# Windowed attention: P transposed by VectorE, PV on 32x64 array tiles, one loop over all pairs

### Which function is being tuned?

```python
def local_attention(q, k, v):          # 16 heads of 64, windows of 32 queries
    # each window of 32 queries sees 64 keys: the window before it, then its own
    sim = jnp.einsum('bhwie,bhwje->bhwij', bq, bk2) * QK_SCALE
    sim = jnp.where(mask, -jnp.finfo(sim.dtype).max, sim)
    attn = jax.nn.softmax(sim, -1)     # P
    out = jnp.einsum('bhwij,bhwje->bhwie', attn, bv2)   # PV
...
for i in range(6):
    x = attn_layer(shift_tokens(x), Wqkv[i], q_scale[i], k_scale[i], Wo[i]) + x
    x = ffn_layer(shift_tokens(x), ln_g[i], ln_b[i], W1[i], b1[i], W2[i], b2[i]) + x
```

### Which lines change?

VectorE transposes P in 32x32 blocks from SBUF to SBUF. PV becomes two accumulated products per head and window of 32 queries (previous window's values, then own), each with a contraction of 32 on a 32x64 array tile; V is laid out as two copies, one in place (`vo`) and one shifted by 32 tokens (`vp`), with 5 DMAs a pair in place of 18. Window w writes PSUM bank w of four, and the scores take the first two of these same banks. `wo` comes in one DMA a layer. All engines get a new order within a step, the pipeline is one pair less deep, and one loop runs over all 96 steps (6 layers of 16 pairs) with the layer worked out from the step's number; the tables of all layers are made at the start.

```diff
-        gp, tp, sp_, po, zp = ps("gp", 2), ps("tp", 1), ps("simp", 2), ps("po", 2), ps("zp", 1)
+        gp, tp, xp, zp = ps("gp", 2), ps("tp", 1), ps("xp", 4), ps("zp", 1)
-        G, T, SIM, PO, Z = bank[0:2], bank[2], bank[3:5], bank[5:7], bank[7]
+        G, T, SIM, PV, Z = bank[0:2], bank[2], bank[3:5], bank[3:7], bank[7]
...
-            for L in range(DEPTH):
-                layer_frames(L)
-            for f in range(AHEAD):
-                frame(DEPTH * B + f, f, DEPTH)
+            for q in range(-1, AHEAD):
+                frame(q)
+            with eng.Fori(AHEAD, DEPTH * B - 1) as q:
+                frame(q)
+            for q in range(DEPTH * B - 1, DEPTH * B + AHEAD):
+                frame(q)
...
+                sp.dma_start(vo[:, s], v[:, s]).then_inc(vw_in[s], 16)
+                sp.dma_start(vp[WIN:P, s], v[0:P - WIN, s]).then_inc(vw_in[s], 16)
+                if s:
+                    sp.dma_start(vp[0:WIN, 1], v[P - WIN:P, 0]).then_inc(vw_in[1], 16)
...
-            def pt_copy(q, s):
-                act.wait_ge(pturn_done, q * 2 + (s + 1 + CR))
-                act.wait_ge(pv_done, q * 2 + (s + CR))
-                nc.scalar.activation(pT[:].rearrange("p (b c) t -> p b (c t)", b=2), po[:], ACT.Copy).then_inc(pt_copied, 1)
...
-                nc.scalar.activation(oT[:].rearrange("p (b c) t -> p b (c t)", b=2), po[:], ACT.Copy).then_inc(o_copied, 1)
+                nc.scalar.activation(oT[:].rearrange("p c (w j) -> p w c j", j=WIN),
+                                     xp[:, :, 0:PAIRS * WIN].rearrange("p w (c j) -> p w c j", j=WIN), ACT.Copy).then_inc(o_copied, 1)
...
+            def p_turn(q, s):
+                dve.wait_ge(norm_done, q * 2 + (s + 1 + CR))
+                dve.wait_ge(pv_done, q * 2 + (s + CR))
+                nc.vector.transpose(pT[:].rearrange("p a b -> p (a b)"), pr[:, s].rearrange("p c n -> p (c n)")).then_inc(tr_done, 1)
...
-            def p_turn(q, s):
-                pe.wait_ge(norm_done, q * 2 + (s + 1 + CR))
-                pe.wait_ge(o_copied, q * 2 + (s + CR))
+            def outputs(q, s):
+                tile = q * 2 + s
+                pe.wait_ge(vw_in[s], q * VW_PER_TILE[s] + (VW_PER_TILE[s] + CR))
+                pe.wait_ge(tr_done, tile + (1 + CR))
+                pe.sem_inc(pv_begun, 1)
                 for c in range(PAIRS):
-                    last = nc.tensor.transpose(PO[c // 4][:, c % 4 * P:(c % 4 + 1) * P], pr[:, s, c, :], ident[:])
-                last.then_inc(pturn_done, 1)
-
-            def outputs(q, s):
-                pe.wait_ge(vw_in[s], q * VW_PER_TILE[s] + (VW_PER_TILE[s] + CR))
-                pe.wait_ge(pt_copied, q * 2 + (s + 1 + CR))
-                pe.sem_inc(pv_begun, 1)
-                for c in range(4):
-                    for w in range(WINS):
-                        col = slice(c * P + w * WIN, c * P + (w + 1) * WIN)
-                        for g in range(2):
-                            for ab in range(2):
-                                rows, to, pair = slice(ab * DH, (ab + 1) * DH), (g + ab) % 2 * DH, c + 4 * g
-                                last = mm(PO[ab][to:to + DH, col], vw[rows, s, w, pair * DH:(pair + 1) * DH],
-                                          pT[rows, pair, w * WIN:(w + 1) * WIN], start=True, stop=True, skip_group_check=True)
+                    for half, src in enumerate((vp, vo)):
+                        for ab in range(2):
+                            at = ab * CH + c * DH
+                            for w in range(WINS):
+                                rows = slice(w * WIN, (w + 1) * WIN)
+                                last = mm(PV[w][ab * DH:(ab + 1) * DH, c * WIN:(c + 1) * WIN], src[rows, s, at:at + DH],
+                                          pT[rows, 4 * c + 2 * ab + half, :], start=(half == 0), stop=(half == 1), skip_group_check=True)
                 last.then_inc(pv_done, 1)
```

More of the change, by code:

```diff
@@ L29 @@
 KQ = 4
-AHEAD = 3
+AHEAD = 2
+LOADED = 3
+WO_LOADS = 16
 MASKED = -1.0e25
@@ L39 @@
 CR = 4
+FR = CR + NT
 CHUNK_COL = [0, INNER, CH, INNER + CH]
@@ L217, in stream, with has, layer_of, tile_at @@
         def stream(eng, frame):
-            def layer_frames(L):
-                for f in range(AHEAD):
[L222 to L225, removed]
-            for L in range(DEPTH):
-                layer_frames(L)
-            for f in range(AHEAD):
-                frame(DEPTH * B + f, f, DEPTH)
[L232 to L244, removed]
+            for q in range(-1, AHEAD):
[4 more added lines that the diff above has]
+                frame(q)
+        def has(p):
+            return not isinstance(p, int) or 0 <= p < DEPTH * B
+        def layer_of(p):
+            return p // B if isinstance(p, int) else (p >> 4).with_bounds(min_val=0, max_val=DEPTH - 1)
+        def tile_at(p, s):
+            return p % B * TPB + s if isinstance(p, int) else (p & (B - 1)) * TPB + s
         block = ctx.enter_context(nc.Block())
@@ L326, in layer_loads @@
                     load_w2(0)
-                    for f in range(AHEAD):
+                    for f in range(LOADED):
                         bands(q + f, 0)
@@ L453, in ffn_gated, with frame @@
                 nc.gpsimd.tensor_tensor(hm[:, s], ha[:, s], gg[:, s], ALU.mult).then_inc(f_hm, 1)
-            def frame(q, f, L):
-                new, one, two = has(0, f, L), has(1, f, L), has(2, f, L)
+            def frame(q):
+                ahead, new, one, two = (has(q + 1), has(q), has(q - 1), has(q - 2))
                 if one:
+                    rotary_sum(q - 1, 1, 3)
                     rotate(q - 1, 1, 0)
+                if new:
+                    rotary_sum(q, 0, 0)
+                if ahead:
+                    load_x(q + 1, 0)
+                if one:
                     rotate(q - 1, 1, 1)
                 if new:
-                    rotary_sum(q, 0, 0)
+                    rotary_sum(q, 0, 1)
                 if one:
@@ L473, in frame @@
                 if new:
+                    rotary_sum(q, 0, 2)
+                    rotary_sum(q, 0, 3)
                     rotate(q, 0, 1)
[L475 to L479, removed]
                     rotary_sum(q, 1, 0)
@@ L482, in frame @@
                 if two:
-                    ffn_gated(q - 2, 0)
-                    ffn_gated(q - 2, 1)
+                    ffn_residual(q - 2)
+                if one:
+                    normalise(q - 1, 1)
                 if new:
                     rotary_sum(q, 1, 2)
-                    rotary_sum(q, 1, 3)
-                if edge(f, L, 2) and L < DEPTH - 1:
-                    new_tables(L + 1)
+                if two:
+                    ffn_gated(q - 2, 0)
+                if ahead:
+                    load_x(q + 1, 1)
+                if two:
+                    ffn_gated(q - 2, 1)
             pool.wait_ge(b1_out, 16 * DEPTH)
-            nc.gpsimd.memset(vw[:, 0, 0, :], 0.0).then_inc(vw_zero, 1)
-            new_tables(0)
+            nc.gpsimd.memset(vp[0:WIN, 0], 0.0).then_inc(vw_zero, 1)
+            for L in range(DEPTH):
+                new_tables(L)
             pool.wait_ge(x_full, B)
-            pool.sem_inc(xs_begun, 1)
-            nc.gpsimd.tensor_copy(xs[:], x[:, 0, :]).then_inc(xs_ready, 1)
             stream(pool, frame)
@@ L626, in ffn_h_copy, with frame @@
                 nc.scalar.activation(hT[:, s, :], T[:, 0:3 * P], ACT.Copy).then_inc(f_hTc, 1)
-            def frame(q, f, L):
-                new, one, two, three = (has(k, f, L) for k in range(4))
+            def frame(q):
+                ahead, new, one, two = (has(q + 1), has(q), has(q - 1), has(q - 2))
                 if new:
[L631 to L636, removed]
+                    y_copy(q, 1)
                     square(q, 0, 1)
+                if two:
+                    o_copy(q - 2, 1)
                 if one:
                     t_copy(q - 1, 1, 0)
+                if new:
+                    square(q, 0, 2)
+                    square(q, 0, 3)
+                if one:
                     t_copy(q - 1, 1, 1)
                 if new:
-                    square(q, 0, 2)
+                    guess_log(q, 0)
                 if one:
@@ L657, in frame @@
                     ffn_squares(q - 2)
+                if new:
+                    t_copy(q, 0, 0)
+                    t_copy(q, 0, 1)
+                    square(q, 1, 0)
+                    square(q, 1, 1)
                 if one:
                     exps(q - 1, 1)
+                if ahead:
+                    y_copy(q + 1, 0)
                 if new:
-                    t_copy(q, 0, 0)
-                    square(q, 1, 0)
-                    t_copy(q, 0, 1)
+                    t_copy(q, 0, 2)
                 if one:
@@ L682, in frame @@
                     ffn_h_copy(q - 2, 0)
-                if one:
-                    o_copy(q - 1, 1)
+                if new:
+                    guess_log(q, 1)
+                    guess_exp(q, 1)
+                if ahead:
```

(253 more changed lines are left out.)

207 lines of the change are left out of this document (69 added, 138 removed).

### What does the profiler show before the change?

One profiled execution on the slowest core, in us unless ns is written; L12 is line 12 of the kernel. 1 busy time (PEld: TensorE's weight loads), 2 busy tenths in 40 slices (PEclk: granted clock), 3 DMA queues, 4 the chain that ended last, 5 costly groups with the idle time before them and its releaser, 6 DMA issues.

```text
span 3615.9 us, 157969 instructions
## 1 busy us (share of the span) xinstructions
PE 3365.9 (93%) x64546; PEld 2409.6 (67%) x64546; DVE 2702.8 (75%) x3954; ACT 2418.2 (67%) x4545; POOL 2469.9 (68%) x2110
## 2 busy tenths in 40 slices
PE   5558999999999999999999999999999999999996
PEld 3335676766767776677776677776677776677775
DVE  5657777777777777777777777777777777777774
ACT  2336777766677776677776777776677766677774
POOL 1217777777777777777777777777777777677773
PEclk8779999999999999999999999999999999999998
DMA  3002222222222232222222222223222223222221
GB/s 98 12 16 65 57 55 61 58 74 72 57 63 56 55 83 73 57 54 62 58 68 77 59 62 55 59 68 83 56 55 64 55 55 87 60 60 59 55 62 50
DMA packets 148245, 220.22 MB, mean 61 GB/s; under 512 B 31013, under 2 KB 48563, under 8 KB 148025
## 3 DMA queue, kind: packets, MB, share of 16 engines
q1 hardware_dynamic: 148026, 217.08, 22.4%
HBM read 24.01 MB, written 4.21 MB: 8 GB/s over the span
## 4 chain that ended last, share of the span: by engine, by line
PE 84%; DVE 7%; issue 4%; ACT 3%; POOL 1%; DVEq 0%; SPq 0%; DMA 0%; ACTq 0%; POOLq 0%
PE gp L1029 16%; PE po L1080 11%; PE zp L1087 10%; PE gp L1032 9%; PE simp L1059 7%; PE tp L1040 7%; PE po L1067 5%; DVE prod L803 5%; PE gp L1103 4%; PE gp L1106 3%; PE zp L1117 3%; PE tp L1111 2%; PE simp L1052 2%; PE zp L1099 2%; ACT sq L560 2%
## 5 line engine op out<-in xcount | busy, mean ns | idle before, releaser
L421 POOL TENSOR_TENSOR rsum<-prod 128x512 f32<-128x512 f32 x768 | 975.7, 1275 | 393.7 <-DVE prod L803 382.8
L803 DVE TENSOR_TENSOR prod<-gp,tables 128x1024 f32<-128x1024 f32 x768 | 930.7, 1219 | 73.5 <-ACT sq L560 50.4
L429 POOL TENSOR_TENSOR rsum<-rsum,rn 128x1024 f32<-128x1024 f32 x384 | 726.2, 1902 | 291.8 <-DVE rn L826 291.8
L1029 PE MATMUL gp<-wqkv,yT 128*128 128x512 f32 x1536 | 808.8, 609 | 23.0 <-issue 7.4
L560 ACT ACTIVATE sq<-gp 128x512 f32<-128x512 f32 x768 | 460.1, 599 | 135.8 <-PE gp L1029 134.1
L1040 PEld LDWEIGHTS tp<-ident,rsum 128*128 128x128 f32 x3072 | 361.7, 142 | 268.9 <-issue 132.7
L435 POOL TENSOR_TENSOR pr<-pr,pinv 128x1024 f32<-128x1024 f32 x192 | 365.3, 1903 | 186.6 <-DVE pinv L849 179.0
L1040 PE MATMUL tp<-ident,rsum 128*128 128x128 f32 x3072 | 472.8, 277 | 6.2 <-POOL rsum L429 3.7
L1080 PEld LDWEIGHTS po<-pT,vw 64*64 64x64 f32 x24576 | 382.2, 135 | 123.0 <-issue 111.4
L810 DVE TENSOR_REDUCE n<-sq 128x16 f32<-128x1024 f32 x384 | 464.1, 1209 | 0.0
L1080 PE MATMUL po<-pT,vw 64*64 64x32 f32 x24576 | 407.1, 220 | 34.0 <-issue 33.8
(11 more groups left out here) (242 smaller groups left out, 5087.1 us busy)
## 6 DMA issues: line engine op xcount, KB each, us to landing
vw<-v SPq DMA_DIRECT2D x1152, 128.0 KB, 2.3
vw<-v SPq DMA_DIRECT2D x576, 64.0 KB, 2.0
wqkv<-in_L_ffn_Wqkv SPq DMA_DIRECT2D x24, 256.0 KB, 3.1
wqkv<-in_L_ffn_Wqkv SPq DMA_DIRECT2D x6, 512.0 KB, 3.7
wo<-in_L_ffn_Wo SPq DMA_DIRECT2D x24, 128.0 KB, 3.0
x<-in_L_attn_x SPq DMA_DIRECT2D x4, 512.0 KB, 8.0
out<-x SPq DMA_DIRECT2D x4, 512.0 KB, 4.4
x<-in_L_ffn_W SPq DMA_DIRECT2D x1, 2046.0 KB
```

The lines of the kernel that those rows point to most:

```text
L421: nc.gpsimd.tensor_tensor(rsum[:, c].rearrange("p (h x d) -> p h x d", x=2, d=DH // 2), straight, crossed[:, :, ::-1, :], ALU.add).then_in ...
L429: nc.gpsimd.tensor_tensor(both, both, rn[:, 2 * i * HPC:(2 * i + 2) * HPC, None].to_broadcast([P, 2 * HPC, DH]), ALU.mult).then_inc(rot_do ...
L803: nc.vector.tensor_tensor(prod[:, c % 2].rearrange("p (w h d) -> p w h d", w=2, d=DH), G[c % 2][:, None, :].to_broadcast([P, 2, CH]).rearr ...
L1029: last = mm(G[c % 2], yT[:, s, 0:P], wqkv[:, CHUNK_COL[c]:CHUNK_COL[c] + CH], start=True, stop=True)
```

### How fast was the old version?

| | |
|---|---|
| median of 3 runs | 3627.0 us (3613.74 to 3627.95) |
| profiled execution | 3617.73 us, span 3615.9 us |
| granted TensorE clock, mean | 0.978 |
| PE busy | 3365.9 us (93%) |
| PE weight loads busy | 2409.6 us (67%) |
| DVE busy | 2702.8 us (75%) |
| POOL busy | 2469.9 us (68%) |
| ACT busy | 2418.2 us (67%) |
| chain that ended last | PE 84%, DVE 7%, issue 4%, ACT 3% |

### What happened to the run time?

New time over old: 1.3839, so slower.

| | before | after |
|---|---|---|
| median | 3627.47 us (3613.74 to 3630.33, 4 runs) | 5016.17 us (5001.45 to 5027.28, 4 runs) |
| ratio of after to before | | 1.3839, 95% interval 1.3793 to 1.3884 |
| granted TensorE clock, mean | 0.978 | 0.855 |
| PE busy | 3365.9 us (93%) | 3879.8 us (78%) |
| DVE busy | 2702.8 us (75%) | 2987.4 us (60%) |

The kernel became 38% slower. These are lines of the page of the changed kernel: busy times, the granted clock along the span in tenths, the queues (packets, MB, share of the engines), and the shares of the chain that ended last.

The account below looks back on a forecast made before the run. TensorE was taken as the bound, before and after. A step falling from 33.7 to 30.8 us saves 284 us over some 98 steps, layer edges 25 us: 3627 - 284 - 25, about 3318, rounded to 3310 us (3190 to 3440).

Parts of the forecast that it names:

- the PV products stay at 128 a tile: TensorE's PV: the count of products a tile was taken as unchanged at 128, each with half the contraction.
- the sum: TensorE's work a step: 32.7 us, less 1.85 for P transposes and 0.8 for PV, gives 30.1 us; 0.7 idle, step 30.8.
- the price of PV: PV on TensorE: 1.5 to 2.0 us a tile against 2.00 us, 0.4 us saved a tile, 0.8 us a step.
- 2.9 us a step: Whole pipeline step of two tiles: forecast gain from 33.7 to 30.8 us, 284 us over some 98 steps.
- The layer edges: Edges between layers, no longer unrolled in the single loop: 25 us more gain added.
- VectorE's transpose of 128x1024: Block transposes added to VectorE, two a step at 1.23 us each, bringing it to 28.3 us a step.
- TensorE's P transposes and ScalarE's copies: Two P transposes a step removed from TensorE, 1.85 us together, and with them two ScalarE copies.
- The named way to slower: Scores and PV sharing banks: order hides neither handover, 7.0 us a step lost, about 4030 us; chance of slower 0.08.

### Why was the prediction wrong?

The prediction was 3310 us (3190 to 3440), with a chance of 0.08 for slower. Measured were 5016 us, 1.384 times the time before.

**The main cause: TensorE's code no longer stays on the chip.** The change doubles PV's products, which takes TensorE from 1345 to 1825 matmul and weight-load records a step, and the loop's code is loaded again in every step: 861 instruction packets in place of 164, nine a step. In one step of 47.4 us (33.7 us before) TensorE stands still five times for 1.1 to 2.5 us, 9.2 us together, and then runs partly at the lower clock (0.50 granted behind the longest wait, 0.855 on average, 0.978 before). With the score products of 3 of 8 head pairs left out and nothing else changed, 1633 records a step, the kernel took 3621 us with 30 packets. So about 1395 us of the time belong to the reloading; the work left out is 1.1 us a step, at most 107 us of that, and leaving out twice as much gave the same 3618 us. The proof from the other side: the kernel before with each PV product computed twice, 1857 records a step, took 5054 us and 818 packets, where its extra work explains 4010 us, an estimate. The Trainium skill, "Runtime: NRT & Kernel Launch", section "Instruction fetch mechanics", gives TensorE a first-in-first-out buffer of 128 KiB that is refilled in blocks of 16 KiB. The packets of 16.4 kB and PV's holes every 256 records agree with it; its word that the crossing of a block is mostly hidden does not, with holes of 1.6 to 2.5 us inside PV.

**The step that failed: "the PV products stay at 128 a tile", and a sum without a term for the code.** They do not stay. The 24576 records of before are 128 a tile, but a float32 product is two records here, so these were 64 products; the changed loop has 8 x 2 x 2 x 4 = 128 products and 256 records, 49152 in all. With this slip the price of PV came out too low, and the longer code did not show: the sum put its loading at nothing without a reason, and it cost about 14 us a step (at most 1395 / 96 = 14.5), where 2.9 us a step were forecast as won.

**The price of PV was mis-sized.** Forecast were 1.5 to 2.0 us a tile, 1.6 us in the sum, against 2.00 us before. Where nothing holds it up, PV took 2.67 us: 0.67 us lost a tile, where 0.4 us saved were counted. That is 2.1 us a step, about 205 us over 96 steps. A record did become cheaper in the new shape, 10.4 ns (2.67 us / 256) against 15.6 ns (2.00 us / 128), but not enough for twice the records.

**A new wait was missed.** The new order puts the small guard of the norms (a maximum with a constant on VectorE, 321 ns before) next to GpSimd's passes of 1.3 and 1.9 us, and it ends only with them, 0.67 and 1.90 us in the chain of a step. With 3 of 8 score products left out, so that the loop is kept, the step was 33.9 us, no better than the 33.7 us before; with the guard left out as well it was 31.75 us and the kernel took 3419 us in place of 3621 us. So with the code kept, the held guard took 202 us. In the 3419 us 3 of 8 score products are missing, about 1.1 us a step or 107 us, which would come back now that TensorE is full; that makes some 3525 us, an estimate.

**The layer edges were taken too small.** The 25 us counted for them rested on no row. Before, the steps around the edges took 33.1 to 39.0 us, in sum some 59 us above the 33.8 us of the others, while in the one loop with its code kept every steady step takes 33.9 us.

**What held.** VectorE's transpose of 128x1024 was taken at 1.23 us and measured 1.24 us. TensorE's P transposes and ScalarE's copies did go. The named way to slower, scores and PV waiting for each other's banks, did not come: without the guard and 3 of 8 score products, and with the banks still shared, TensorE was busy for 599 of 600 us.

**Left open.** The changed kernel with all its products and a loop short enough to be kept was not run. Which part of the 1395 us is standing still and which the lower clock was not separated over the whole run. In the one step told above the waits make 9.2 us of the 13.7 us by which it is longer than before. From the run with 3 of 8 scores out to the changed kernel the issue share grows from 7% of 3618 us to 18% of 5000 us, about 650 us, and TensorE's busy time by 600 us, of which up to 107 us are the scores.

### What carries over to other kernels?

Before a product is split, count the records of the loop's body on that engine, not the products in the source, and look at the instruction queue of the page: packets that grow with the steps of a loop mean that its code is loaded again in each. The cost came at an edge, not in proportion: from 1441 to 1633 records a step the time stayed at 3620 us, from 1633 to 1825 it went from 3621 to 5016 us. And a small operation in the chain can be as long as what another engine does at that moment, so its length in the old order says nothing about the new one.

### What did the runs show of the hardware?

- A TensorE loop of 1633 matmul and weight-load records was loaded once (30 packets in the run), one of 1761 about by half in each pass (446), one of 1825 wholly (861, nine a pass).
- Loading code was not hidden under dense short matmuls: 128 matmuls of 32x64 ran for 1.48 us, and the wait for the next 16.4 kB was 1.60 to 1.99 us beside it.
- A VectorE maximum over 128x32, with the constant in the instruction or in a tile, ended 0.04 us after the GpSimd pass in flight, 1.90 us in place of 0.32 us on average before. The Newton products of the same shape took 0.17 to 0.19 us where GpSimd stood idle, waiting for their result (2.08 us); the one that came under a GpSimd pass, in the run without the guard, took 0.35 us and ended 0.05 us after the pass. Other VectorE operations were not held: a reduction of 128x1024 began 0.04 us into a GpSimd pass and took 1.21 us, 1.19 us being its mean in the changed kernel. By what rule one is held and another not was not tested.
